# FFN weight units in 16-bit high and low parts: both parts as exact products of the FP4 code with a shortened scale and with the scale's rest

## The chip, the cores and the metric

One Trainium2 chip, all 8 cores, one launch. Each core computes 512 of the 4 x 1024 tokens: two cores share a batch entry, and each takes every other tile of 128 rows. The cores do not exchange data. The metric is the device time of the slowest core in microseconds (us).

## The reference

For each batch entry a tile of tokens goes through two branches that meet in a product:

```python
xn = _layernorm(x, axis=-1)
s = _L0_attn_ref(xn, Wqkv, bqkv, Wo, bo)          # 16 heads of 32, causal, ALiBi
g = _silu(_L0_ffn_ref(xn, gate_up_packed, gate_up_scales, down_packed, down_scales))
x = x + s * g
# in the FFN branch:
vals = _FP4_LUT[nib].reshape(out_f, in_p * 8)      # 0, .5, 1, 1.5, 2, 3, 4, 6 and their negatives
w = vals * repeat(scales.astype(float32).T, 128)   # one float16 scale for 128 inputs of an output
h = silu(x @ w_gate.T) * (x @ w_up.T)
y = h @ w_down.T;  y = y / sqrt(mean(y * y) + eps)
```

x is [4, 1024, 512] float32, the FFN is 512 to 2 x 1408 and back to 512. The FFN's weights come as 4-bit codes, eight in a 32-bit word.

## The kernel before

**Arithmetic.** TensorE works on 16-bit floats. A 32-bit value a is held as a high part (a rounded to 16 bits) and a low part (a minus the high part). A product takes three matmuls: high by high, high by low, low by high. So almost everything that TensorE reads is split first: ScalarE writes the high part, VectorE or GpSimd subtracts for the low part.

**Stages.** A prologue normalises eight token tiles (`x`), turns them, and computes value tiles (`v`, 8) and the first group of queries and keys (`qk`, 3 products). Then come 66 steps. Step s handles one query tile of one head, 16 heads by four tiles of widths 256, 1024, 512 and 768 keys: the scores of tile s + 2, the turned probabilities of tile s - 1, the products with values of tile s - 2. Between them `fill_plan` deals out 36 matmul pieces of other work by a budget of about eight matmuls a step: nine further q/k products, 11 gate and 11 up tiles of the FFN (12 matmuls each), and four output tiles `y` (33 each). After the steps the output projection, the gating and the residual follow.

**Who does what in a step.** ScalarE: `exponent` (line 871), high part of the turned probabilities (847), first reads of finished products. VectorE: `masked_max` (1058, over the scores, with a small read of the accumulator), low part of the probabilities (1009), second reads, `head_out`, `w_to_lo` (998, low part of a weight piece), and `decode` (1032 to 1045). GpSimd: low parts of q/k (565) and of the hidden values (602), `head_out` (590, 594), and the scaled FFN weights (577). SyncE issues every DMA, in its program's order: `load_heads(h)` copies a head's q and k into place, eight DMAs, and `turn_weights(d)` issues the DMA transpose of unit d. Every engine runs its list in order; semaphores connect the lists.

**FFN weights.** The codes of 128 inputs by up to four tiles of 128 outputs are one unit, 35 in all (unit d), in nine batches (six of gate and up, three of down; the sixth has two tiles a unit instead of four). Per batch `decode(k, half)` runs twice on VectorE, three instructions each: it turns the 4-bit codes into 8-bit floats by shifts and masks in the tile `code_bits`, which holds two batches. From them GpSimd's `dec_scaled(d)` multiplies codes by scales into 32-bit values in `staged`, which holds two units; ScalarE's `dec_to_hi(d)` (881) casts them to the high part in one of four row tiles (`dec_rows`, in `x_region`); VectorE's `dec_to_lo(d)` (1116) subtracts for the low part; SyncE's transpose turns the row tile into `wgu_sb` or, for the down batches, into the space of `wqkv_sb`. `dec_scaled(d)` waits for `dec_to_lo(d - 2)`.

**What sets the order.** The tables `bits_from` and `dec_from` give the steps of a batch's two unpackings and of its units (one a step): an unpacking of batch k comes at least four steps after that of k - 1 and after the last unit of k - 2. Units 0 to 3 belong to the prologue, whose order for ScalarE and TensorE is the list `PROLOGUE`. The first tile of a batch pair (`gate`, `weights_ready`) waits for the batch's transposes.

Of the kernel before, what the change touches and what calls it, by code (L numbers as in the profile page):

```python
# [17 lines left out]
ALU = mybir.AluOpType  # L18
# [7 lines left out]
P = 128  # L26
# [73 lines left out]
ROWS = 4  # L100
# [8 lines left out]
def gated_attention_ffn(nc, x, wqkv, colb_t, bv, wo, bo, gu_packed, gu_scales, dn_packed, dn_scales,  # L109
# [38 lines left out]
    for _, _, _, ng in batches:  # L148
# [6 lines left out]
                ("qk", 0), ("x", 6), ("x", 7), ("dec", 0), ("v", 4), ("dec", 1), ("qk", 1), ("dec", 2), ("qk", 2),  # L155
                ("v", 5), ("dec", 3), ("v", 6), ("v", 7)]
# [58 lines left out]
    LO_BY_DVE = [True for d in range(DECS)]  # L215
# [7 lines left out]
    with ExitStack() as ctx:  # L223
# [29 lines left out]
        staged = x_region[:, 2048:3072].rearrange("p (c n) -> p c n", c=2)  # L253
# [21 lines left out]
        scales_f32 = sb("scales_f32", [P, scale_at[-1]], F32)  # L275
# [58 lines left out]
        codes = sem("codes")  # L334
        scales_done = sem("scales_done")
        dec_made = sem("dec_made")
        dec_hi = sem("dec_hi")
        dec_lo = [sem("dec_lo_pool"), sem("dec_lo_dve")]
# [87 lines left out]
        def lo_made(d):  # L426

            return dec_lo[LO_BY_DVE[d]], sum(LO_BY_DVE[e] == LO_BY_DVE[d] for e in range(d + 1))

# [4 lines left out]
        def dec_blocks(d):  # L434

            k = batch_of[d]
            g = d - first_dec[k]
            _, _, no, ng = batches[k]
            made = code_bits[:, k % 2, 0:no * ng, :, :].bitcast(F8).rearrange("p (t g) q b -> p g t (q b)", g=ng)[:, g, :, 0:256:2]
            at = scale_at[k]  # L440
            scales = scales_f32[:, at:at + no * ng].rearrange("p (t g) -> p g t", g=ng)[:, g, :]
            return made, scales.unsqueeze(2).broadcast_to([P, no, P])
# [4 lines left out]
        def _(sp):  # L447
# [51 lines left out]
            def turn_weights(d):  # L499
# [7 lines left out]
                sp.wait_ge(*lo_made(d))  # L507
# [10 lines left out]
            turn_weights(0)  # L518
            turn_weights(1)
            load_heads(0)  # L520
            turn_weights(2)
            turn_weights(3)
            load_heads(1)
            for s in range(STEPS):
                if s % QT == 1 and s // QT + 2 < HEADS:
# [5 lines left out]
                    if h == HEADS - 2:  # L531

                        sp.wait_ge(dec_lo[0], LO_BY_DVE.count(False))
                        sp.wait_ge(dec_lo[1], LO_BY_DVE.count(True))
# [15 lines left out]
        def _(pool):  # L550
# [17 lines left out]
            def dec_scaled(d):  # L568

                pool.wait_ge(codes, batch_of[d] + 1)  # L570
                if d == 0:
                    pool.wait_ge(scales_done, 1)
                    pool.wait_ge(unit_full, unit["x", 5] + 1)
                if d >= 2:
                    pool.wait_ge(*lo_made(d - 2))
                made, scales = dec_blocks(d)
                nc.gpsimd.tensor_tensor(staged[:, d % 2, 0:dec_width(d)].rearrange("p (t n) -> p t n", n=P), made,  # L577
                                        scales, ALU.mult).then_inc(dec_made, 1)

            def dec_to_lo(d):  # L580
                pool.wait_ge(dec_hi, d + 1)
                nc.gpsimd.tensor_tensor(dec_rows_of(d, 1), staged[:, d % 2, 0:dec_width(d)], dec_rows_of(d, 0),
                                        ALU.subtract).then_inc(dec_lo[0], 1)
# [44 lines left out]
            nc.gpsimd.tensor_scalar(scales_f32[:, :], scales_in[:, :], DEC_SCALE, None, ALU.mult).then_inc(scales_done, 1)  # L628
            dec_scaled(0)
            dec_scaled(1)  # L630
            qk_to_lo(0)
            dec_scaled(2)
            qk_to_lo(1)
            dec_scaled(3)
            qk_to_lo(2)
# [629 lines left out]
```

## Time and profile before

| | us |
|---|---|
| runs of the kernel | 256.94, 258.49, 273.41 (median 258.49) |
| the profiled execution | 257.43 |
| its span, slowest core | 255.6 |
| spans of the eight cores | 253.1 to 255.6 |
| mean granted TensorE clock of the cores | 0.99 to 1.00 |
| TensorE, VectorE, ScalarE, GpSimd busy | 239.0, 207.5, 166.6, 108.2 |
| DMA read from and written to HBM | 9.58 MB, 1.05 MB |

The span runs from the first to the last instruction of the slowest core; the profiled execution's time is 1.8 us more. Rows of the profile read: line of the kernel, engine, operation, tile written <- tiles read, shape; then busy time, mean duration in ns, idle time before. A matmul's row is longer than the turn it takes, since matmuls are pipelined and their ends are modelled. Names: PE is TensorE, DVE VectorE, ACT ScalarE, POOL GpSimd, SPq the DMA queue of SyncE.

### The profile page before, as it was taken

How to read it: one execution, taken by the hardware profiler on the slowest of the kernel's cores; microseconds unless marked ns; L12 is line 12 of the kernel's file. 1: busy time of each engine (PE TensorE's matmuls, PEld its weight loads, DVE VectorE, ACT ScalarE, POOL GpSimd, SP SyncE). 2: the span in 40 equal slices, each digit the busy share in tenths (PEclk: the TensorE clock that was granted, in tenths of full speed). 3: DMA queues.
4: the chain of work that ended last, by engine and by line, in shares of the span. 5: the costliest groups of instructions: out<-in, count | busy, mean ns of one | idle time of the engine just before them, and what ended most of it. 6: DMA issues, size and time to landing. Idle time of an engine off the chain costs nothing.

```text
span 255.6 us, 5247 instructions; the slowest of 8 cores (253.1 to 255.6 us)
## 1 busy us (share of the span) xinstructions
PE 239.0 (93%) x1813; PEld 138.6 (54%) x1813; DVE 207.5 (81%) x448; ACT 166.6 (65%) x295; POOL 108.2 (42%) x122
## 2 busy tenths in 40 slices
PE   6889999599897988999999999999999999999993
PEld 2344444255563554566575655655666666666541
DVE  4669966658999999978989999999898668777245
ACT  2533565358897677867866896878676578678220
POOL 2016786105537362343540774626540340306683
PEclk9999999889999999999999999999999999999998
DMA  6998334426363636332463313574889320310004
GB/s 173 271 303 227 104 60 98 102 60 94 90 76 83 122 90 128 84 113 64 90 99 71 73 39 75 117 149 105 88 111 186 110 53 13 99 65 4 1 3 164
DMA packets 49803, 25.93 MB, mean 101 GB/s; under 512 B 38128, under 2 KB 44400, under 8 KB 49648
## 3 DMA queue, kind: packets, MB, share of 16 engines
q1 hardware_dynamic: 49776, 25.59, 45.8%
q8 instruction: 15, 0.25, 0.4%
q14 instruction: 12, 0.10, 0.1%
HBM read 9.58 MB, written 1.05 MB: 42 GB/s over the span
## 4 chain that ended last, share of the span: by engine, by line
PE 68%; DVE 16%; issue 6%; DMA 4%; ACT 3%; SPq 1%; DVEq 0%; ACTq 0%
PE work L677 40%; PE pt L669 12%; PE ops L764 5%; DVE pt_sb L1009 4%; PE longs L744 3%; DVE x_region L1116 3%; DMA h_region<-in_wqkv 3%; DVE scores_sb L1058 3%; PE longs L778 2%; PE shorts L744 2%; DMA wgu_sb<-x_region 1%; PE work L778 1%; PE shorts L778 1%; DVE code_bits L1040 1%; ACT tf L859 1%
## 5 line engine op out<-in xcount | busy, mean ns | idle before, releaser
L847 ACT ACTIVATE pt_sb<-pt 128x512 f16<-128x512 f32 (+1 forms) x96 | 46.9, 523 | 32.6 <-PE pt L669 32.2
L677 PE MATMUL work<-xT,wgu_sb 128*128 128x512 f16 x264 | 64.1, 384 | 2.7 <-DMA wgu_sb<-x_region 2.7
L1009 DVE SCALAR_TENSOR_TENSOR pt_sb<-pt,pt_sb 128x512 f16<-128x512 f32 (+1 forms) x96 | 54.6, 596 | 14.4 <-ACT pt_sb L847 14.1
L871 ACT ACTIVATE scores_sb<-scores_sb,mn 128x256 f32<-128x256 f32 (+1 forms) x64 | 53.1, 829 | 11.8 <-DVE mn L1058 11.4
L577 POOL TENSOR_TENSOR x_region<-code_bits,scales_f 128x512 f32<-128x512 fp8e5 (+1 forms) x35 | 36.6, 1052 | 28.5 <-DVE x_region L1116 25.1
L669 PE MATMUL pt<-ident,scores_sb 128*128 128x128 f32 x320 | 46.1, 274 | 0.9 <-DVE pt_sb L1009 0.6
L669 PEld LDWEIGHTS pt<-ident,scores_sb 128*128 128x128 f32 x320 | 37.1, 141 | 12.9 <-issue 5.3
L677 PEld LDWEIGHTS work<-xT,wgu_sb 128*128 128x128 f16 x264 | 24.2, 98 | 26.8 <-DVE vals L1074 3.1
L677 PE MATMUL work<-xT,wqkv_sb 128*128 128x512 f16 x144 | 34.2, 379 | 0.6 <-issue 0.6
L1058 DVE CUSTOM_DVE_ANT_0 scores_sb<-longs,dist 128x1024 f32<-128x1024 f32 (+1 forms) x32 | 34.6, 1082 | 0.0
L677 PE MATMUL work<-wqkv_sb,h_region 128*128 128x512 f16 x132 | 31.4, 379 | 0.0
L602 POOL TENSOR_TENSOR h_region<-th,h_region 128x512 f16<-128x512 f32 x11 | 13.0, 1183 | 43.2 <-ACT h_region L913 43.2
L764 PEld LDWEIGHTS ops<-vals,pt_sb 128*128 128x128 f16 x640 | 27.9, 97 | 4.6
L764 PE MATMUL ops<-vals,pt_sb 128*128 128x66 f16 x640 | 29.8, 193 | 0.0
L1116 DVE TENSOR_TENSOR x_region<-x_region 128x512 f16<-128x512 f32 (+1 forms) x35 | 27.6, 790 | 1.9 <-ACT x_region L881 1.9
L565 POOL TENSOR_TENSOR qk_nat<-tf,qk_nat 128x512 f16<-128x512 f32 x12 | 14.8, 1231 | 16.8 <-ACT qk_nat L866 16.8
L881 ACT CAST x_region<-x_region 128x512 f16<-128x512 f32 (+1 forms) x35 | 20.8, 594 | 0.9 <-POOL x_region L577 0.8
L677 PEld LDWEIGHTS work<-xT,wqkv_sb 128*128 128x128 f16 x144 | 13.3, 98 | 14.3 <-issue 0.8
L677 PE MATMUL work<-wqkv_sb,xT 128*128 128x512 f16 x84 | 18.9, 379 | 1.1 <-DVE xT L1007 1.1
L1058 DVE CUSTOM_DVE_ANT_0 scores_sb<-shorts,dist 128x256 f32<-128x256 f32 (+1 forms) x32 | 17.6, 548 | 2.9 <-PE shorts L744 2.9
L677 PEld LDWEIGHTS work<-wqkv_sb,h_region 128*128 128x128 f16 x132 | 12.0, 98 | 11.6
L744 PE MATMUL longs<-k,q 128*128 128x512 f16 x64 | 17.7, 359 | 0.3 <-DVE mn L1058 0.2
(79 smaller groups left out, 274.6 us busy)
## 6 DMA issues: line engine op xcount, KB each, us to landing
k<-qk_nat SPq DMA_DIRECT2D x64, 64.0 KB, 2.0
h_region<-in_wqkv SPq DMA_DIRECT2D x12, 256.0 KB, 8.4
q<-qk_nat SPq DMA_DIRECT2D x64, 32.0 KB, 1.8
x_region<-in_x SPq DMA_DIRECT2D x3, 512.0 KB, 9.4
x_region<-in_wo SPq DMA_DIRECT2D x1, 1024.0 KB, 7.4
x_region<-in_x SPq DMA_DIRECT2D x1, 1024.0 KB, 6.8
out<-x_region SPq DMA_DIRECT2D x4, 256.0 KB, 2.1
code_region<-in_gu_packed SPq DMA_DIRECT2D x1, 704.0 KB, 7.9
```

The costliest lines, as they stand in the source:

```text
L565: nc.gpsimd.tensor_tensor(qk_nat[:, buf, 1, cols], tf[:, i % 2, :], qk_nat[:, buf, 0, cols], ALU.subtract).then_inc(qk_lo, 1)
L577: nc.gpsimd.tensor_tensor(staged[:, d % 2, 0:dec_width(d)].rearrange("p (t n) -> p t n", n=P), made, scales, ALU.mult).then_inc(dec_made, 1)
L669: mm = nc.tensor.transpose(pt[u % 2][:, i * P:(i + 1) * P], source(i), ident[:, :])
L677: mm = nc.tensor.matmul(dst, *terms[i], start=(i == 0), stop=(i == n - 1))
L744: mm = nc.tensor.matmul(slots[s % 2][:, c:e], q4[:, h % 2, i * P:(i + 1) * P], k4[:, h % 2, c:e], start=True, stop=True)
L764: mm = nc.tensor.matmul(dst, pt_sb[:, place, c, b * P:(b + 1) * P], vals[:, t, h, :], start=(t == 0 and c == 0), stop=(t == 2 * i + 1 and ...
L847: nc.scalar.activation(dst, src, ACT.Copy, scale=scale).then_inc(unit_hi, 1)
L871: nc.scalar.activation(scores_of[n], scores_of[n], ACT.Exp, bias=mn[:, s % 4:s % 4 + 1], scale=-1.0).then_inc(exp_done, 1)
L881: nc.scalar.copy(dec_rows_of(d, 0), staged[:, d % 2, 0:dec_width(d)]).then_inc(dec_hi, 1)
L1009: nc.vector.scalar_tensor_tensor(out=dst, in0=src, scalar=scale, in1=hi, op0=ALU.mult, op1=ALU.subtract).then_inc(unit_lo, 1)
L1058: nc.vector.tensor_tensor_reduce(scores_of[n], slots[s % 2][:, 0:WIDTH[n]], dist[:, S - WIDTH[n]:S], -SLOPES[s // QT] / QK_SCALE ** 2, 3e3 ...
L1116: nc.vector.tensor_tensor(dec_rows_of(d, 1), staged[:, d % 2, 0:dec_width(d)], dec_rows_of(d, 0), ALU.subtract).then_inc(dec_lo[1], 1)
```

## The change

Scales are float16. `cut_scales` on VectorE clears the two lowest bits of each (`scales_cut`); GpSimd forms two 32-bit tables in `scales_f32`, the shortened scale and the rest (scale minus shortened scale), both times a power of two. A code has at most two significant bits, the shortened scale nine, the rest two; so code by shortened scale and code by rest are both exact in 16 bits, and their sum is the weight. The high part is now the first product and the low part the second: no 32-bit value is formed, nothing is rounded, and no subtraction is needed.

- `MAKER` names the engine of a unit: ScalarE for units 1 and 3, GpSimd for all others. On GpSimd one `tensor_tensor` writes both parts of a unit; on ScalarE there are eight activations of 128 columns, four tiles by two parts.
- `dec_scaled`, `dec_to_hi` and `dec_to_lo` and the tile `staged` are gone. There are eight row tiles instead of four (`ROWS`). A unit waits for its batch's codes and for the transpose of the unit eight before.
- On SyncE the transposes of units 0 to 3 stand together ahead of `load_heads(0)`; there remains one transpose a unit (two where a unit has two tiles). The load of `wo` waits for the last four units' transposes.
- In `PROLOGUE` the units come earlier for ScalarE; GpSimd makes units 0 and 2 and then the three q/k low parts, which stood between the units before.
- In a step GpSimd's unit stands behind the low parts and `head_out`; it stood ahead of them.
- The unpackings of batches 2 to 4 have a step more of distance to the units of k - 2. By the tables' rules the unpackings of batches 3, 4, 5, 6 and 8 come one step later (batch 3 at steps 7 and 9, 4 at 13 and 15, 5 at 17 and 19), those of 2 (steps 2 and 4) and 7 (33 and 35) stay; the units of batches 3, 6 and 8 come one step later too (13 to 16, 35 to 38, 45 to 47), the others stay.

```diff
@@ tables
-ROWS = 4
+ROWS = 8
-                ("qk", 0), ("x", 6), ("x", 7), ("dec", 0), ("v", 4), ("dec", 1), ("qk", 1), ("dec", 2), ("qk", 2),
-                ("v", 5), ("dec", 3), ("v", 6), ("v", 7)]
+                ("qk", 0), ("x", 6), ("x", 7), ("dec", 0), ("dec", 1), ("v", 4), ("dec", 2), ("dec", 3), ("qk", 1),
+                ("qk", 2), ("v", 5), ("v", 6), ("v", 7)]
-            bits_from[k] = max(bits_from[k - 1] + 4, dec_from[k - 2] + batches[k - 2][3], BITS_FROM)
+            bits_from[k] = max(bits_from[k - 1] + 4, dec_from[k - 2] + batches[k - 2][3] + (k < 5), BITS_FROM)
-    LO_BY_DVE = [True for d in range(DECS)]
+    MAKER = ['act' if d in (1, 3) else 'pool' for d in range(DECS)]
@@ common
+        def dec_free(engine, d):
+            engine.wait_ge(codes, batch_of[d] + 1)
+            engine.wait_ge(scales_done, 1)
+            if d >= ROWS:
+                engine.wait_ge(*dec_in(d - ROWS))
+            else:
+                engine.wait_ge(unit_full, unit["x", d] + 1)
@@ SyncE
-            turn_weights(0)
-            turn_weights(1)
+            for d in range(first_dec[1]):
+                turn_weights(d)
             load_heads(0)
-            turn_weights(2)
-            turn_weights(3)
             load_heads(1)
@@ GpSimd
-            def dec_scaled(d):
...
-                if d >= 2:
-                    pool.wait_ge(*lo_made(d - 2))
-                made, scales = dec_blocks(d)
-                nc.gpsimd.tensor_tensor(staged[:, d % 2, 0:dec_width(d)].rearrange("p (t n) -> p t n", n=P), made,
-                                        scales, ALU.mult).then_inc(dec_made, 1)
+            def make_dec(d):
+                dec_free(pool, d)
+                no = dec_width(d) // P
+                nc.gpsimd.tensor_tensor(
+                    dec_rows[d % ROWS][:, :, 0:dec_width(d)].rearrange("p c (t n) -> p c t n", n=P),
+                    dec_codes(d).unsqueeze(1).broadcast_to([P, 2, no, P]),
+                    dec_scales(d).unsqueeze(3).broadcast_to([P, 2, no, P]), ALU.mult).then_inc(dec_made["pool"], 1)
-            nc.gpsimd.tensor_scalar(scales_f32[:, :], scales_in[:, :], DEC_SCALE, None, ALU.mult).then_inc(scales_done, 1)
+            pool.wait_ge(scales_short, 1)
+            nc.gpsimd.tensor_scalar(scales_f32[:, 0, :], scales_cut[:, :], DEC_SCALE, None,
+                                    ALU.mult).then_inc(scales_short, 1)
+            nc.gpsimd.tensor_tensor(scales_f32[:, 1, :], scales_in[:, :], scales_cut[:, :],
+                                    ALU.subtract).then_inc(scales_short, 1)
+            pool.wait_ge(scales_short, 3)
+            nc.gpsimd.tensor_scalar(scales_f32[:, 1, :], scales_f32[:, 1, :], DEC_SCALE, None,
+                                    ALU.mult).then_inc(scales_done, 1)
@@ ScalarE
-            def dec_to_hi(d):
...
-                nc.scalar.copy(dec_rows_of(d, 0), staged[:, d % 2, 0:dec_width(d)]).then_inc(dec_hi, 1)
+            def make_dec(d):
+                dec_free(act, d)
+                for c in range(2):
+                    for n in range(dec_width(d) // P):
+                        mm = nc.scalar.activation(dec_rows_of(d, c)[:, n * P:(n + 1) * P], dec_codes(d)[:, n, :],
+                                                  ACT.Copy, scale=dec_scales(d)[:, c, n:n + 1])
+                mm.then_inc(dec_made["act"], 1)
@@ VectorE
-            def dec_to_lo(d):
-                dve.wait_ge(dec_hi, d + 1)
-                nc.vector.tensor_tensor(dec_rows_of(d, 1), staged[:, d % 2, 0:dec_width(d)], dec_rows_of(d, 0),
-                                        ALU.subtract).then_inc(dec_lo[1], 1)
+            def cut_scales():
+                dve.wait_ge(scales_loaded, 32)
+                nc.vector.tensor_scalar(scales_cut[:, :].bitcast(U32), scales_in[:, :].bitcast(U32), 0xFFFCFFFC, None,
+                                        ALU.bitwise_and).then_inc(scales_short, 1)
```

Line numbers differ between the two programs: the product on GpSimd is line 577 before and 586 now, the low part of q/k 565 and 580, of the hidden values 602 and 608, `head_out` 590, 594 and 596, 600.

GpSimd from step 3 to about step 10, before. A row of `x_region<-code_bits` is one unit (x2 are two in a row), `qk_nat` a q/k low part, `xo` the two instructions of `head_out`, `h_region` a low part of hidden values; the first of the units here is unit 7.

```order
L577 TENSOR_TENSOR x_region<-code_bits,scales_f 128x512
L565 TENSOR_TENSOR qk_nat<-tf,qk_nat 128x512
L590 TENSOR_TENSOR xo<-ored,rsum 128x4x32
L594 TENSOR_TENSOR xo<-xo,bv_sb 128x4x32
L577 TENSOR_TENSOR x_region<-code_bits,scales_f 128x512
L565 TENSOR_TENSOR qk_nat<-tf,qk_nat 128x512
L577 TENSOR_TENSOR x_region<-code_bits,scales_f 128x512
L602 TENSOR_TENSOR h_region<-th,h_region 128x512
L577 TENSOR_TENSOR x_region<-code_bits,scales_f 128x512
L590 TENSOR_TENSOR xo<-ored,rsum 128x4x32
L594 TENSOR_TENSOR xo<-xo,bv_sb 128x4x32
L577 TENSOR_TENSOR x_region<-code_bits,scales_f 128x512 x2
```

GpSimd over the same stretch, changed; the first two of the units here are units 6 and 7.

```order
L586 TENSOR_TENSOR x_region<-code_bits,scales_f 128x1024 x2
L580 TENSOR_TENSOR qk_nat<-tf,qk_nat 128x512
L596 TENSOR_TENSOR xo<-ored,rsum 128x4x32
L600 TENSOR_TENSOR xo<-xo,bv_sb 128x4x32
L580 TENSOR_TENSOR qk_nat<-tf,qk_nat 128x512
L586 TENSOR_TENSOR x_region<-code_bits,scales_f 128x1024
L608 TENSOR_TENSOR h_region<-th,h_region 128x512
L586 TENSOR_TENSOR x_region<-code_bits,scales_f 128x1024
L596 TENSOR_TENSOR xo<-ored,rsum 128x4x32
L600 TENSOR_TENSOR xo<-xo,bv_sb 128x4x32
L586 TENSOR_TENSOR x_region<-code_bits,scales_f 128x1024 x2
```

Each unit has twice the elements, stands behind the low parts and `head_out` of its step, and units 6 and 7, and 10 and 11, stand with nothing between them.

ScalarE in the prologue, before, from unit 0 on: `x_region` are the casts of units, `vals` the read of a value tile, `tf` and `qk_nat` a q/k product's read and high part, `wqkv_sb` a weight piece's high part.

```order
L881 CAST x_region<-x_region 128x512
L892 ACTIVATE vals<-work 128x16x32
L881 CAST x_region<-x_region 128x512
L859 ACTIVATE tf<-work,colb,col 128x512
L866 CAST qk_nat<-tf 128x512
L881 CAST x_region<-x_region 128x512
L859 ACTIVATE tf<-work,colb,col 128x512
L866 CAST qk_nat<-tf 128x512
L892 ACTIVATE vals<-work 128x16x32
```

ScalarE over the same stretch, changed.

```order
L887 ACTIVATE x_region<-code_bits,scales_f 128x128 x8
L900 ACTIVATE vals<-work 128x16x32
L887 ACTIVATE x_region<-code_bits,scales_f 128x128 x8
L868 ACTIVATE tf<-work,colb,col 128x512
L875 CAST qk_nat<-tf 128x512
L868 ACTIVATE tf<-work,colb,col 128x512
L875 CAST qk_nat<-tf 128x512
L900 ACTIVATE vals<-work 128x16x32
```

The first value tile's read (value tile 4) now has eight small instructions ahead of it, and the q/k reads have sixteen ahead of them; the casts of units 0 to 3 are gone.

## Rows read from the trace of the kernel before

**Rows 1.** Page, parts 1 and 5: busy us and shares; groups

```profile
PE 239.0 (93%) x1813; PEld 138.6 (54%) x1813; DVE 207.5 (81%) x448; ACT 166.6 (65%) x295; POOL 108.2 (42%) x122
...
L1116 DVE TENSOR_TENSOR x_region<-x_region 128x512 f16<-128x512 f32 (+1 forms) x35 | 27.6, 790 | 1.9 <-ACT x_region L881 1.9
...
L881 ACT CAST x_region<-x_region 128x512 f16<-128x512 f32 (+1 forms) x35 | 20.8, 594 | 0.9 <-POOL x_region L577 0.8
```

**Rows 2.** Busy us (instructions) of each engine by stretch, clock

```profile
core 2: us, PE busy (x) PEld busy (x) DVE busy (x) ACT busy (x) POOL busy (x), PEclk, DMA share, GB/s
...
45.00:58.40 13.40, 10.72 (x62) 5.70 (x61) 8.66 (x19) 6.23 (x11) 1.05 (x1) 0.87 0.37 82
58.40:103.50 45.10, 40.43 (x347) 23.77 (x344) 43.69 (x93) 36.52 (x64) 21.77 (x23) 1.00 0.56 99
103.50:145.40 41.90, 41.89 (x356) 26.21 (x355) 37.61 (x85) 31.00 (x56) 17.75 (x23) 1.00 0.38 82
145.40:161.00 15.60, 15.19 (x134) 8.99 (x133) 15.02 (x33) 12.95 (x24) 8.29 (x9) 1.00 0.33 70
```

**Rows 3.** TensorE's waits: who for whom, us, times, longest

```profile
PE shorts L744 <- DVE mn L1058: 3.9, 4, 1.6
PE work L677 <- DMA wgu_sb<-x_region: 2.7, 1, 2.7
```

**Rows 4.** Timeline of the prologue: start, us, engine, line, operation

```profile
32.41 0.60 ACT L892 ACTIVATE vals<-work 128x512 f16<-128x512 f32 x1
...
43.75 1.54 DVE L1116 TENSOR_TENSOR x_region<-x_region 128x512 f16<-128x512 f32 x1
...
48.54 3.02 PE L677 MATMUL work<-xT,wgu_sb 128*128 128x512 f16 x8 [2.68 <-DMA wgu_sb<-x_region]
49.03 0.08 DVE L1058 DVE_READ_ACCUMULATOR2_ANT mn<- 128x1 f32 x1
...
51.79 0.85 PE L744 MATMUL longs<-k,q 128*128 128x512 f16 x2
```

**Rows 5.** Timeline of TensorE: score blocks at steps 4 and 18

```profile
60.35 0.38 PE L744 MATMUL shorts<-k,q 128*128 128x512 f16 x1
...
105.22 0.27 PE L744 MATMUL shorts<-k,q 128*128 128x256 f16 x1
```

**Rows 6.** Chain of waits (start, us, what): four steps apart

```profile
116.93 0.87 PE pt L669 x8
117.80 1.73 PE work L677 x8
...
128.30 0.87 PE pt L669 x8
```

**Rows 7.** Groups by line and shape: busy us, mean ns

```profile
L847 ACT ACTIVATE pt_sb<-pt 128x512 f16<-128x512 f32 x64 | 36.4, 594 | 27.1 <-PE pt L669 26.9
...
L847 ACT ACTIVATE pt_sb<-pt 128x256 f16<-128x256 f32 x32 | 12.2, 380 | 5.6 <-PE pt L669 5.4
L1033 DVE TENSOR_SCALAR code_bits<-code_region 128x256 uint32<-128x256 uint32 x7 | 2.9, 417 | 0.0
...
L1037 DVE TENSOR_SCALAR code_bits<-code_region 128x256 uint32<-128x256 uint32 x7 | 3.6, 521 | 0.0
```

**Rows 8.** Line 1116 alone: busy us (count) in one stretch

```profile
58.40:103.50 45.10, 10.05 (x12) 1.00 0.56 99
```

**Rows 9.** Tile code_bits: ns min/median/max, first and last start

```profile
L577 POOL TENSOR_TENSOR x_region<-code_bits,scales_f x35: 617/1048/1530, 30.7 to 184.6; 128x512 f32<-128x512 fp8e5 x31, 128x256 f32<-128x256 fp8e5 x4
...
L1045 DVE TENSOR_SCALAR code_bits<-code_bits x9: 293/426/565, 30.1 to 171.8; 128x512 uint32<-128x512 uint32 x7, 128x256 uint32<-128x256 uint32 x1, 128x384 uint32<-128x384 uint32 x1
```

**Rows 10.** Timeline of GpSimd and VectorE around one unpacking

```profile
89.69 1.05 POOL L577 TENSOR_TENSOR x_region<-code_bits,scales_f 128x512 f32<-128x512 fp8e5 x1
89.76 1.13 DVE L1032 TENSOR_SCALAR raised<-code_region 128x256 uint32<-128x256 uint32 x1
...
90.81 0.28 DVE L1033 TENSOR_SCALAR code_bits<-code_region 128x256 uint32<-128x256 uint32 x1
```

More of the change, by code:

```diff
@@ L424, in dec_rows_of, with made, dec_in, dec_codes @@
             return dec_rows[d % ROWS][:, c, 0:dec_width(d)]
-        def lo_made(d):
-            return dec_lo[LO_BY_DVE[d]], sum(LO_BY_DVE[e] == LO_BY_DVE[d] for e in range(d + 1))
+        def made(d):
+            return dec_made[MAKER[d]], MAKER[:d + 1].count(MAKER[d])
         def turned_count(d):
             return 16 * sum(1 + (dec_width(e) < 4 * P) for e in range(d % ROWS, d + 1, ROWS))
-        def dec_blocks(d):
+        def dec_in(d):
+            return dec_turned[d % ROWS], turned_count(d)
+        def dec_codes(d):
             k = batch_of[d]
@@ L506, in turn_weights @@
                     sp.wait_ge(work_full, number["qk", 3 * GROUPS - 1] + 1)
-                sp.wait_ge(*lo_made(d))
+                sp.wait_ge(*made(d))
                 if kind == "gu" and no < 4:
@@ L531, in _ @@
                     if h == HEADS - 2:
-                        sp.wait_ge(dec_lo[0], LO_BY_DVE.count(False))
-                        sp.wait_ge(dec_lo[1], LO_BY_DVE.count(True))
+                        for d in range(DECS - ROWS // 2, DECS):
+                            sp.wait_ge(*dec_in(d))
                         sp.dma_start(wo_in, wo).then_inc(wo_loaded, 16)
@@ L627, in _ @@
             pool.wait_ge(scales_loaded, 32)
-            nc.gpsimd.tensor_scalar(scales_f32[:, :], scales_in[:, :], DEC_SCALE, None, ALU.mult).then_inc(scales_done, 1)
[L629 to L635, printed above, removed]
+            pool.wait_ge(scales_short, 1)
[6 more added lines that the diff above has]
+                                    ALU.mult).then_inc(scales_done, 1)
+            for d in range(first_dec[1]):
+                if MAKER[d] == "pool":
+                    make_dec(d)
+            for i in range(3):
+                qk_to_lo(i)
             pool.wait_ge(bias_in, 16)
@@ L638, in _ @@
             for s in range(LAST + 1):
-                if s - 1 in dec_at and not LO_BY_DVE[dec_at[s - 1]]:
-                    dec_to_lo(dec_at[s - 1])
-                if s + 1 in dec_at:
-                    dec_scaled(dec_at[s + 1])
                 for kind, i in ENDED[s]:
@@ L649, in _ @@
                     nc.gpsimd.tensor_scalar(bo_sb, bo_sb, V_SCALE * W_SCALE, None, ALU.mult).then_inc(bias_done, 1)
+                if s + 1 in dec_at and MAKER[dec_at[s + 1]] == "pool":
+                    make_dec(dec_at[s + 1])
                 if s in (LAST - 3, LAST - 2):
@@ L872, in exponent @@
                                      ).then_inc(exp_done, 1)
-            def dec_to_hi(d):
-                act.wait_ge(dec_made, d + 1)
-                if d >= ROWS:
-                    act.wait_ge(dec_turned[d % ROWS], turned_count(d - ROWS))
-                else:
-                    act.wait_ge(unit_full, unit["x", 3] + 1)
-                nc.scalar.copy(dec_rows_of(d, 0), staged[:, d % 2, 0:dec_width(d)]).then_inc(dec_hi, 1)
+            def make_dec(d):
[5 more added lines that the diff above has]
+                mm.then_inc(dec_made["act"], 1)
             def first_read(kind, i):
@@ L936, in _ @@
                 elif kind == "dec":
-                    dec_to_hi(i)
+                    if MAKER[i] == "act":
+                        make_dec(i)
                 else:
@@ L961, in _ @@
                     out_to_hi(OUT_STEP[s])
-                if s in dec_at:
-                    dec_to_hi(dec_at[s])
+                if s in dec_at and MAKER[dec_at[s]] == "act":
+                    make_dec(dec_at[s])
                 if s == LAST:
@@ L1026, in decode @@
                 if k >= 2:
-                    dve.wait_ge(dec_made, first_dec[k - 1])
+                    for maker in sorted(set(MAKER)):
+                        if maker in MAKER[:first_dec[k - 1]]:
+                            dve.wait_ge(dec_made[maker], MAKER[:first_dec[k - 1]].count(maker))
                 words = words.rearrange("p t (g w) -> p t g w", w=16)
@@ L1193, in _ @@
                     out_to_lo(OUT_STEP[s])
-                if s in dec_at and LO_BY_DVE[dec_at[s]]:
-                    dec_to_lo(dec_at[s])
                 if s == LAST:
```

33 lines of the change are left out of this document (12 added, 21 removed).

## The prediction

> **What bounds the kernel now.** I read the page first: TensorE is busy 93% of the span, VectorE 81%, ScalarE 65%, GpSimd 42% [rows 1]. A share over the span hides stages, so the busy time by stretch comes next [rows 2]. From 103.5 us on TensorE is practically never idle (41.89 of 41.90 us up to 145.40), and there nothing done on another engine can win time. Before that two stretches have room: 45.0 to 58.4 (10.72 busy of 13.40, clock 0.87) and 58.4 to 103.5 (40.43 of 45.10), where VectorE is busy 43.69 us, 97%. The list of waits names both causes: 3.9 us for the masked maximum (`masked_max`) and 2.7 us for the transposed FFN weights [rows 3].
>
> The first hole is one event. TensorE ends the projections near 45, does two score blocks, and waits for the transpose of FFN unit 3, whose rest VectorE subtracts from 43.75 to 45.29 only. Gate 0 starts at 48.54 [rows 4], and then at half clock: its eight matmuls and one score block take until 51.79, 0.43 us for one where a free stretch shows eight in 1.73, 0.216 each [rows 4, 6]. So hole and clock cost 2.7 + about 1.6 us.
>
> The second hole: step 4 starts at 60.35 and step 18 at 105.22, 44.9 us for 14 steps [rows 5]. Four undisturbed steps take 128.30 - 116.93 = 11.37 us [rows 6], so 14 take 39.8; steps 5 and 16 have four matmuls fewer in the plan (2 x 0.86), which leaves 38.1. These steps lose 6.8 us to VectorE. Of later stretches only 145.4 to 161 shows idle time worth a number, 0.41 us [rows 2]. A matmul's row is longer than its turn (0.38 against 0.22), so idle time is understated: 4.7 us stand for 6.8 in the full stretch. I put what the later steps lose at 1 to 2.5 us; the tail is untouched.
>
> **What the change removes.** VectorE loses 35 subtractions of 0.79 us, 27.6 us in all [rows 1]; 10.05 us of them (12) lie in the full stretch [rows 8]. ScalarE loses 35 casts of 0.59 us, 20.8 us [rows 1], hidden now except as a link in a chain. The staging buffer goes, and with it GpSimd's wait for VectorE's subtraction two units back.
>
> **What it adds.** GpSimd writes both parts of a unit in one product of 1024 elements per partition, 33 times; ScalarE writes units 1 and 3 in eight pieces of 128 each. No row shows 1024 elements. Of today's product 512 take 1.05 us as median, and the shortest of the four with 256 took 0.62 [rows 9]: 0.43 us for 256 more, so 1.05 + 2 x 0.43 = 1.91 us. Twice the whole row would be 2.1, the upper end; the lower is 1.05, if writing 16 bits were free of the element rate. I take 1.9. (The Trainium skill, GPSIMD Engine Reference, section 3.1, counts 2.6 cycles an element for two inputs in fp32; that is an estimate of 2.2 us plus dispatch, 2.4 us. The trace's 1.05 us for 512 of these mixed types is below that rate; by the page the sum below would be about 2.5 us worse.) GpSimd goes from 108.2 to about 108 + 33 x 0.9 = 138 us, in the full stretch from 21.8 to about 34 (twelve of 1.9 for eleven of 1.05) of some 41: not a bound by itself. Consumers have room: the plan makes a unit two to ten steps ahead of the tile that reads it, and the three later unpackings use one step (2.8 us) of that.
>
> ScalarE's pieces: 512 from PSUM take 0.594, 256 take 0.380 [rows 7], so 128 about 0.28; sixteen are 4.5 us, eight of them ahead of the read of value tile 4, which it did at 32.41 [rows 4]. With them the read comes near 34.5, its second half on VectorE near 35.3; the third q/k product needs that bank at about 34.9. I charge 0.9 us of lateness for TensorE up to 46.1, for this and for the three scale instructions on GpSimd, one of them there today, that meet the first unpacking.
>
> **Prologue.** All four units are made near 37 us and turned before 43, so gate 0 finds its weights. Then the limit of step 1 is the second masked maximum, which ended at 49.11 [rows 4]. VectorE has four subtractions less ahead of it, but TensorE is 0.9 late, and two weight splits meet GpSimd's units 4 and 5, which no longer wait: I leave it at 49.1. Step 1 began at 51.79, so the gain is 2.7 us. Ends: 1.5 (head 0's q and k land 1 us later, since the third q/k rest now stands behind two long products on GpSimd) and 3.5.
>
> **The full stretch.** VectorE without the subtractions has 43.69 - 10.05 = 33.6 us of work in 38.1, a slack of 4.5 us. If nothing else changed, the 6.8 us would come back nearly whole. But VectorE is blocked by GpSimd. The row to learn: an unpacking instruction of 0.28 us starts at 89.76 and takes 1.13; GpSimd's product ran from 89.69 to 90.74; the next one takes 0.28 [rows 10]. On average the seven of a form take 0.42 and 0.52 instead of 0.28 [rows 7], while the nine that read back the bits (line 1045) reach 0.565 at most, at a median of 0.426 [rows 9]. Reads from PSUM show nothing of the kind. About 25 instructions of steps 2 to 18 work from SBUF to SBUF: 21 of the unpacking, four weight splits. By chance alone one would meet GpSimd in 34/41 of cases and lose on average 0.85 us, 0.7 each. Before, chance would give 48% (21.77 of 45.10) x 0.53 = 0.25 us for each; the rows show 0.14 and 0.24 for two forms and nearly nothing for a third, about half, because GpSimd's product often started when VectorE released it. That order goes: in the order of the changed program the products of units 6 and 7 and of 10 and 11 stand back to back (14 and 15 too), and the unpackings of steps 4 and 15 fall on such pairs. So between 0.35 and 0.7 for each, 9 to 17 us; I take 10.5, of which I take 1.5 as paid already. Added work 9, slack 4.5: a loss of 4.5 to 5 stays instead of 6.8. Gain 2 us, ends +6 and -4.
>
> **After step 18.** TensorE hides nearly everything; VectorE loses 17 us of subtractions and gains perhaps 8 of blocking. Of 1 to 2.5 us lost there now I count 0.3 back, ends +1.5 and -1.5. Sum: 2.7 + 2 + 0.3 = 5.0 us, from the profiled execution's 257.43 (span 255.6 and 1.8 around it): **252.4**. The median of the runs shown, 258.49, is 1.1 above that execution, the lowest 256.94; I give 252.5.
>
> **Rivals.** *The blocking stays at half of chance or below.* For it: the measured surcharge of before. Against: products are twice as long and start freely. Then the stretch gives 5 to 6, the later steps 1: 257.4 - 2.7 - 5.3 - 0.9 = 248.5. Chance 0.27.
>
> *Given back in full.* Surcharge of 13 us in the stretch, loss as before: only the prologue's gain, less some later blocking: 256. Chance 0.21.
>
> *Slower.* The two engines take turns strictly: each of three unpacking instructions waits for a whole 1.9 us product, and VectorE carries the sum into its maximum. From 17 us of surcharge the stretch costs 4 more than now, later steps 1.5, and with a product of 2.5 us more: 257.4 - 1.5 + 5.5 = 261. It decides from about 16 us of surcharge (33.6 + 14.4 = 48 against 44.9 now). For it: the 1.13 us row. Chance 0.12. (The Trainium skill, SBUF — State Buffer, section Who interferes with whom, states this rule: the port pair shared by VectorE and GpSimd is an exclusive lock, and whoever comes later fully blocks for the other's whole instruction. By that rule, the trace agrees: 1.13 us against 0.28.)
>
> Forecast 0.40. Clearly faster (over 2%, about what a measurement of this kernel can tell from no change) are the second case and half of the first; slower only the last. The range 248 to 258.5 leaves out the outer part of the best case and of the worst.
>
> **What would show it.** Prologue: no wait of TensorE for wgu_sb, no clock dip after 48 us, step 1 at 49.1. Product: 1.9 us. Blocking: unpacking rows with means of 0.6 to 1.0 us, single ones of 2. Step 4 to step 18: 42 to 43 us (38 to 39 in the better rival, over 47 in the worst). Wrong if the product takes over 2.3 us, if SyncE's transposes stand behind a late GpSimd, or if q and k of the first heads come later than 47 us.

## The result, and the profile after

| | before | changed |
|---|---|---|
| median (lowest to highest), us | 257.54 (256.94 to 258.49) | 266.52 (265.93 to 266.81) |
| profiled execution, its span | 257.43, 255.6 | 266.59, 264.8 |
| spans of the eight cores | 253.1 to 255.6 | 260.1 to 264.8 |
| mean granted clock | 0.99 to 1.00 | 0.97 to 0.99 |

The changed kernel is slower: ratio 1.034 (95% interval 1.030 to 1.039), where the forecast was 252.5 us and the range ended at 258.5. In a few runs of several kernels some cores show a lower granted clock and the time is 16 to 39 us longer (273.41 us in the kernel before); all medians here and below leave these runs out.

Page of the changed kernel, parts 1, 2 and 5, against [rows 1]:

```profile
PE 242.9 (92%) x1813; PEld 141.0 (53%) x1813; DVE 198.4 (75%) x414; ACT 153.9 (58%) x276; POOL 130.6 (49%) x122
...
PEclk9999999999997799799999999998999999999998
...
L586 POOL TENSOR_TENSOR x_region<-code_bits,scales_f 128x1024 f16<-128x1024 fp8e5 (+1 forms) x33 | 60.9, 1858 | 1.3 <-DVE code_bits L1056 1.2
```

All removed work is gone (DVE has 34 instructions fewer, ACT 19), and the product takes the 1.86 us of the estimate. But VectorE was relieved of 27.6 us of subtractions and is only 9.1 us less busy. The strip of the clock (slices of 6.62 us) has dips in slices 13, 14 and 17 (from 79.4 and 105.9 us) and 28 (from 178.8), none of them foreseen. TensorE's waits, against [rows 3]:

```profile
PE longs L753 <- DVE mn L1069: 11.6, 6, 3.8
PE shorts L753 <- DVE mn L1069: 1.7, 1, 1.7
```

The wait for `wgu_sb` (2.7 us) is gone, and that for the masked maximum has gone from 4.1 us (3.9 of it for `shorts`) to 13.3, the longest one from 1.6 to 3.8. The stretches, against [rows 2] (same columns; 56.30 and 109.30 are the starts of steps 4 and 18 here):

```profile
45.00:56.30 11.30, 11.06 (x76) 6.03 (x76) 9.07 (x21) 7.51 (x13) 2.25 (x2) 1.00 0.31 77
56.30:109.30 53.00, 43.41 (x334) 25.43 (x333) 44.88 (x85) 30.57 (x52) 31.42 (x25) 0.91 0.42 79
109.30:150.00 40.70, 40.70 (x359) 26.20 (x358) 29.74 (x68) 26.85 (x47) 19.57 (x19) 1.00 0.40 88
150.00:182.00 32.00, 27.98 (x224) 16.51 (x223) 27.77 (x58) 19.46 (x34) 19.82 (x17) 0.95 0.39 83
```

The prologue gained as wanted. The stretch of steps 4 to 18 took 53.0 us instead of 44.9 [rows 5], with 9.6 us of TensorE idle and the clock at 0.91. And 150 to 182, where the same steps had 0.55 us idle before, now has 4.0 us idle.

**Balance of the slowest cores.** Up to step 4: 60.35 to 56.30, 4.05 us gained (over all eight cores the median start of step 4 went from 59.56 to 56.09, 3.5 us). Steps 4 to 18: 44.87 to 53.04, 8.2 lost. Steps 18 to 48: 85.78 to 90.79, 5.0 lost. Sum +9.1, and the spans differ by 9.2.

**One collision in full.** Timeline of step 9 and what follows, VectorE, GpSimd and TensorE (start, us, engine, line, operation, idle before):

```profile
76.61 1.91 POOL L586 TENSOR_TENSOR x_region<-code_bits,scales_f 128x1024 f16<-128x1024 fp8e5 x1
76.63 2.44 DVE L1007 SCALAR_TENSOR_TENSOR wqkv_sb<-h_region,wqkv_sb 128x512 f16<-128x512 f32 x1
...
78.48 0.85 POOL L596 TENSOR_TENSOR xo<-ored,rsum 128x128 f32<-128x128 f32 x1
...
78.99 0.48 DVE L1048 TENSOR_SCALAR code_bits<-code_region 128x256 uint32<-128x256 uint32 x1
...
79.40 0.45 POOL L600 TENSOR_TENSOR xo<-xo,bv_sb 128x128 f32<-128x128 f32 x1
79.51 0.63 DVE L1051 SCALAR_TENSOR_TENSOR code_bits<-code_region,code_bits 128x256 uint32<-128x256 uint32 x1
79.81 4.14 POOL L586 TENSOR_TENSOR x_region<-code_bits,scales_f 128x1024 f16<-128x1024 fp8e5 x2
80.17 2.02 DVE L1056 TENSOR_SCALAR code_bits<-code_bits 128x512 uint32<-128x512 uint32 x1
82.11 0.95 DVE L1069 CUSTOM_DVE_ANT_0 scores_sb<-longs,dist 128x768 f32<-128x768 f32 x1
...
83.12 1.03 PE L753 MATMUL longs<-k,q 128*128 128x512 f16 x2 [3.81 <-DVE mn L1069]
...
85.69 3.52 PE L686 MATMUL work<-xT,wgu_sb 128*128 128x512 f16 x8
```

Read it from the top. GpSimd has just ended a low part of hidden values, and nothing in its list has to wait now: a product, `head_out`'s two small instructions (VectorE writes their input until 76.71, while the product runs), and behind them two more products. VectorE has four SBUF-to-SBUF instructions in a row: a weight split and three of the unpacking. The two lists interleave one by one. The weight split takes 2.44 us (0.68 undisturbed, at 74.68 in the same trace), the last unpacking instruction 2.02 (0.43 undisturbed, at 42.12). The four together take 5.57 us where 0.68 + 0.28 + 0.43 + 0.43 = 1.82 is their work: 3.75 us of surcharge, 3.35 of it from the two that met a long product, and the masked maximum behind them is late by that much. TensorE waits 3.81 us. Then it runs at the lower of its two levels, 1.2 instead of 2.4 GHz (the granted clock is 0.50 from 83.1 to 85.7 us): eight matmuls take 3.52 us instead of 1.89 (at 74.59 in this trace). TensorE's steps 10 and 11 last from 76.31 to 89.05, 12.7 us, where undisturbed steps of their widths take 5.9 (2.83 and 3.08). Wait and clock together thus cost 6.8 us there, almost half of what steps 4 to 18 lose (15.2 us against undisturbed steps of the same widths; before, 7.0).

The unpacking rows by shape (busy us, mean ns; seven full batches, 0.28 undisturbed for 1043, 1044 and 1048, 0.43 for 1051 and 1056):

```profile
L1007 DVE SCALAR_TENSOR_TENSOR wqkv_sb<-h_region,wqkv_sb 128x512 f16<-128x512 f32 x12 | 10.8, 913 | 1.3 <-ACT wqkv_sb L849 1.3
...
L1051 DVE SCALAR_TENSOR_TENSOR code_bits<-code_region,code_bits 128x256 uint32<-128x256 uint32 x7 | 7.2, 1030 | 0.2
...
L1056 DVE TENSOR_SCALAR code_bits<-code_bits 128x512 uint32<-128x512 uint32 x7 | 5.3, 757 | 0.2
```

The later loss has the same form, at the unpacking of the last batch (timeline):

```profile
170.51 5.67 POOL L586 TENSOR_TENSOR x_region<-code_bits,scales_f 128x1024 f16<-128x1024 fp8e5 x3
...
172.56 1.85 DVE L1043 TENSOR_SCALAR raised<-code_region 128x192 uint32<-128x192 uint32 x1 [0.65 <-POOL x_region L586]
...
174.34 1.96 DVE L1044 TENSOR_SCALAR code_bits<-code_region 128x192 uint32<-128x192 uint32 x1
...
177.89 0.82 PE L753 MATMUL longs<-k,q 128*128 128x512 f16 x2 [2.36 <-DVE mn L1069]
```

Three products in a row meet two instructions of 0.28 us or less, and each of these takes as long as a product; the first also waits 0.65 us for one of them, which reads the codes of the batch that it overwrites. The other place is the unpacking of batch 6 at 148.4 us, where three instructions take 1.12, 1.15 and 1.15 us beside products of 512 and TensorE waits 1.47.

### The profile page after: what moved, and what is told of

Same layout as the page of the kernel before. It is cut to its first block, busy times and chain, and to the rows that moved or that the text cites. A ratio compares the mean times of both kernels' runs of the same rounds, so it can differ in the third digit from the quotient of the medians.

```text
span 264.8 us, 5164 instructions; the slowest of 8 cores (260.1 to 264.8 us)
## 1 busy us (share of the span) xinstructions
PE 242.9 (92%) x1813; PEld 141.0 (53%) x1813; DVE 198.4 (75%) x414; ACT 153.9 (58%) x276; POOL 130.6 (49%) x122
## 3 DMA queue, kind: packets, MB, share of 16 engines
HBM read 9.58 MB, written 1.05 MB: 40 GB/s over the span
## 4 chain that ended last, share of the span: by engine, by line
PE 65%; DVE 11%; issue 9%; ACT 4%; POOL 4%; DMA 4%; SPq 3%; DVEq 0%; POOLq 0%; ACTq 0%
PE work L686 37%; PE pt L678 12%; PE ops L773 5%; PE longs L753 4%; DMA h_region<-in_wqkv 3%; POOL x_region L586 3%; DVE code_bits L1051 2%; PE longs L787 2%; DVE scores_sb L1069 2%; PE shorts L753 2%; DVE code_bits L1048 1%; DVE wqkv_sb L1007 1%; DVE code_bits L1044 1%; ACT pt_sb L856 1%; DVE pt_sb L1018 1%
## 5 line engine op out<-in xcount | busy, mean ns | idle before, releaser
L1018 DVE SCALAR_TENSOR_TENSOR pt_sb<-pt,pt_sb 128x512 f16<-128x512 f32 (+1 forms) x96 | 54.8, 597 | 34.2 <-ACT pt_sb L856 33.6
L686 PE MATMUL work<-xT,wgu_sb 128*128 128x512 f16 x264 | 66.2, 393 | 0.0
L586 POOL TENSOR_TENSOR x_region<-code_bits,scales_f 128x1024 f16<-128x1024 fp8e5 (+1 forms) x33 | 60.9, 1858 | 1.3 <-DVE code_bits L1056 1.2
L678 PEld LDWEIGHTS pt<-ident,scores_sb 128*128 128x128 f32 x320 | 37.9, 142 | 12.9 <-issue 4.5
L686 PEld LDWEIGHTS work<-xT,wgu_sb 128*128 128x128 f16 x264 | 24.9, 101 | 25.3 <-issue 3.7
L686 PE MATMUL work<-xT,wqkv_sb 128*128 128x512 f16 x144 | 35.1, 385 | 0.6 <-issue 0.6
L773 PEld LDWEIGHTS ops<-vals,pt_sb 128*128 128x128 f16 x640 | 28.8, 99 | 4.6
L773 PE MATMUL ops<-vals,pt_sb 128*128 128x66 f16 x640 | 30.6, 195 | 0.0
L753 PE MATMUL longs<-k,q 128*128 128x512 f16 x64 | 18.2, 367 | 11.6 <-DVE mn L1069 11.6
L580 POOL TENSOR_TENSOR qk_nat<-tf,qk_nat 128x512 f16<-128x512 f32 x12 | 14.2, 1183 | 24.8 <-ACT qk_nat L875 24.8
L596 POOL TENSOR_TENSOR xo<-ored,rsum 128x128 f32<-128x128 f32 x16 | 7.3, 457 | 22.3 <-DVE ored L1078 22.2
L686 PEld LDWEIGHTS work<-wqkv_sb,h_region 128*128 128x128 f16 x132 | 12.0, 98 | 11.6
L686 PEld LDWEIGHTS work<-wqkv_sb,xT 128*128 128x128 f16 x84 | 8.1, 98 | 11.0 <-issue 1.3
## 6 DMA issues: line engine op xcount, KB each, us to landing
h_region<-in_wqkv SPq DMA_DIRECT2D x12, 256.0 KB, 8.1
out<-x_region SPq DMA_DIRECT2D x4, 256.0 KB, 2.1
```

The costliest lines, as they stand in the source:

```text
L580: nc.gpsimd.tensor_tensor(qk_nat[:, buf, 1, cols], tf[:, i % 2, :], qk_nat[:, buf, 0, cols], ALU.subtract).then_inc(qk_lo, 1)
L586: nc.gpsimd.tensor_tensor(dec_rows[d % ROWS][:, :, 0:dec_width(d)].rearrange("p c (t n) -> p c t n", n=P), dec_codes(d).unsqueeze(1).broad ...
L596: nc.gpsimd.tensor_tensor(place, ored[:, :, :], rsum[:, :].unsqueeze(2).broadcast_to([P, QT, DH]), ALU.mult).then_inc(o_norm, 1)
L678: mm = nc.tensor.transpose(pt[u % 2][:, i * P:(i + 1) * P], source(i), ident[:, :])
L686: mm = nc.tensor.matmul(dst, *terms[i], start=(i == 0), stop=(i == n - 1))
L753: mm = nc.tensor.matmul(slots[s % 2][:, c:e], q4[:, h % 2, i * P:(i + 1) * P], k4[:, h % 2, c:e], start=True, stop=True)
```

## The experiments

**The theory after the result:** the time is lost where VectorE's SBUF-to-SBUF instructions and GpSimd's product alternate, and the surcharge goes with the length of the product. **Rivals:** the later unpackings in themselves; the product's place in GpSimd's order; or the new prologue.

### One product of 1024, or two of 512

```diff
-  tensor_tensor(both parts of the unit, 1024 columns)
+  for c in range(2): tensor_tensor(part c, 512 columns)
```

> The changed kernel with one edit: GpSimd writes a unit's two parts by two products of 512 elements instead of one of 1024. The amount of GpSimd's work stays (60.9 us, some 62 with the second start), the length of one instruction halves to about 0.95 us. Theory (VectorE is blocked to the end of the one GpSimd instruction in flight): a blocked unpacking instruction waits 0.95 us at most instead of 1.9, though it may meet more of them; the waits of TensorE for the masked maximum (13.3 us) fall to about half, the dips of the clock behind the 2 to 4 us waits go, time 257 to 261 us. Rival (GpSimd's total work counts, not the length of one): 266 us as the changed kernel.

Measured: 259.00 us, ratio to the kernel before 1.010 (1.006 to 1.014), so about 7 us better than the changed kernel, though GpSimd has more to do:

```profile
L587 POOL TENSOR_TENSOR x_region<-code_bits,scales_f 128x512 f16<-128x512 fp8e5 (+1 forms) x66 | 67.2, 1045 | 1.3 <-DVE code_bits L1057 1.1
```

TensorE's waits:

```profile
PE longs L754 <- DVE mn L1070: 7.2, 6, 2.0
PE shorts L754 <- DVE mn L1070: 1.6, 1, 1.6
```

Six waits for `longs` as in the changed kernel, but 7.2 us instead of 11.6. With `shorts` the waits fall from 13.3 to 8.8 us, by a third and not by the half expected, and one dip of the clock is left, behind the wait at step 9's unpacking (2.02 us now). For these 7 us GpSimd's total load is not the cause (136.5 us busy here, 130.6 there); the length of the single instruction is.

### The product all but gone

```diff
-  tensor_tensor(both parts, 1024 columns)
+  from unit 8 on: tensor_tensor(8 columns of each part)
```

Left out: nearly all of the weights from unit 8 on.

> The changed kernel with the suspected cost taken away: from unit 8 on GpSimd's product writes 8 columns of each part instead of 512, so those weights are not computed (the output is not the reference's); semaphores, transposes, unpackings and order stay. Theory (VectorE is blocked by the length of the products): TensorE's waits for the maximum fall under 2 us, steps 4 to 18 take under 42 us instead of 53, time 246 to 251 us. Rival (the loss comes from the order, the moved unpackings or SyncE's list): 260 us or more.

Measured: 249.67 us, ratio 0.971 (0.968 to 0.973). Steps 4 to 18 take 41.6 us (98.13 - 56.55). The row of the small product:

```profile
L592 POOL TENSOR_TENSOR x_region<-code_bits,scales_f 128x16 f16<-128x16 fp8e5 x27 | 6.2, 242 | 0.0
```

So with all of VectorE's and SyncE's work in the changed order and only GpSimd's time taken out, about 17 us come back. VectorE has slack when GpSimd's products are out of the way. Not all of the stretch's loss is gone: 41.6 us are 3.7 more than undisturbed steps take. Units 4 to 7 are still long products here, and TensorE's wait of 1.7 us at step 6 is that of the changed kernel.

### The new prologue alone

The kernel before, with units 0 to 3 made as in the changed kernel (same order, same engines) and all later units by the old way.

> The kernel before with only the prologue's part of the change: units 0 to 3 as exact products in the new order (GpSimd 0 and 2, ScalarE 1 and 3), all later units by the 32-bit product, the cast and VectorE's subtraction at the steps of before. Theory (the change gains about 3.5 us up to step 4 and loses it and more to blocked unpackings later): 254 to 255 us, that is 3 to 4 us under the kernel before. Rival (what the prologue gains is given back in the full stretch, since VectorE is the limit there from step 4 on): 257 to 258 us.

Measured: 254.79 us, ratio 0.991 (0.988 to 0.995). Step 4 starts at 56.75, step 18 at 101.62: 44.87 us, as before, with the waits of before:

```profile
PE shorts L780 <- DVE mn L1103: 3.9, 4, 1.6
```

The prologue is a gain, 2.2 us of the time (0.0086 x 257), and has no part in the loss.

### The later unpackings undone

```diff
-  dec_from[k - 2] + batches[k - 2][3] + (k < 5)
+  dec_from[k - 2] + batches[k - 2][3]
```

> The changed kernel with the unpackings' extra step taken out, so all unpackings and units stand at the steps of before. Theory (the length of a product counts, not this place): collisions fall elsewhere, 264 to 269 us. Rival (the later unpackings cause the loss, since they now fall on the pairs of products): back to 255 to 260 us.

The edit puts the unpackings of five batches (3, 4, 5, 6 and 8) and the units of three (3, 6 and 8) back by a step. Measured: 261.42 us, ratio 1.017 (1.014 to 1.019), between the two expectations; steps 4 to 18 take 48.2 us (105.65 - 57.46). Both missed: 5.1 us of the loss do hang on the later steps, more than my theory held, but without them the kernel is still slower than before. The waits move, and the longest is 2.8 us instead of 3.8:

```profile
PE shorts L753 <- DVE mn L1069: 9.2, 4, 2.8
PE longs L753 <- DVE mn L1069: 1.9, 2, 1.3
```

### The product ahead of the step's other GpSimd work

```diff
+  make_dec(dec_at[s + 1])   # first in the step
   ... step's items, head_out ...
-  make_dec(dec_at[s + 1])   # last in the step
```

> The changed kernel with GpSimd's product of 1024 elements ahead of the low parts and head_out of its step, where it stood before. Theory (VectorE's unpacking stands right behind its own head_out, which releases two GpSimd instructions and behind them the product; ahead of them the product would run while VectorE reads PSUM): 259 to 264 us, waits of TensorE for the maximum under 10 us. Rival (the place does not matter, only the number of long products): 265 to 268 us.

Measured: 263.91 us, ratio 1.026 (1.024 to 1.027), at the upper end of the first expectation; waits for `longs` 10.7 us in 7, where under 10 were expected, and the longest is still 3.8. It gains 2.6 us over the changed kernel: the place matters a little.

### Half of each unit on ScalarE

From unit 4 on GpSimd writes the high part (512 columns, once) and ScalarE the low part (four activations of 128).

```diff
-  MAKER = ['act' if d in (1, 3) else 'pool' ...]
+  MAKER = ['both' if d >= first_dec[1] else 'act' if d in (1, 3) else 'pool' ...]
```

> The changed kernel, but from unit 4 on GpSimd writes only the high part (one product of 512 elements, about 0.95 us) and ScalarE the low part (four activations of 128, about 1.2 us, at the step where its cast stood). GpSimd's product is then as short as before and VectorE still has no subtraction. Theory: TensorE's waits for the maximum fall below 3 us, the prologue's 3.5 us stay gained: 249 to 253 us, faster than both kernels. Rival (ScalarE becomes late by 31 x 0.6 us more work than with its cast and delays the turned probabilities): 256 to 260 us.

Measured: 256.27 us, ratio 0.996 (0.994 to 0.999). That is about 10 us better than the changed kernel, but 3.3 above the top of what I expected, and inside the range of the rival (a late ScalarE). The trace speaks against that rival: TensorE's waits name VectorE (4.8 us in 5 for `longs`, the longest 2.1), and ScalarE stands nowhere among those of 0.2 us or more. Step 9 told why (timeline):

```profile
77.01 1.05 POOL L591 TENSOR_TENSOR x_region<-code_bits,scales_f 128x512 f16<-128x512 fp8e5 x1
77.03 1.57 DVE L1017 SCALAR_TENSOR_TENSOR wqkv_sb<-h_region,wqkv_sb 128x512 f16<-128x512 f32 x1
...
79.36 2.42 POOL L591 TENSOR_TENSOR x_region<-code_bits,scales_f 128x512 f16<-128x512 fp8e5 x2
...
79.71 1.15 DVE L1066 TENSOR_SCALAR code_bits<-code_bits 128x512 uint32<-128x512 uint32 x1
...
81.80 0.61 PE L763 MATMUL longs<-k,q 128*128 128x512 f16 x2 [2.09 <-DVE mn L1079]
...
83.80 3.18 PE L696 MATMUL work<-xT,wgu_sb 128*128 128x512 f16 x8
```

It is the same collision at the same step with a product half as long: a wait of 2.09 us is left, and half clock after it. It is the table that puts the second unpacking of batch 3 on step 9, behind VectorE's `head_out` and a weight split, where GpSimd has products and its own part of `head_out` to do. So the next run joined the two edits.

### Half on ScalarE, and the later unpackings undone

> e3 (GpSimd the high part, ScalarE the low part, the product behind the step's other work) with the unpackings at the steps of before; that is e7 without the product's place ahead. If e7's gain over e3 (6.7 us) is the tables': 249 to 251 us; if it is the product's place: 254 to 257 us. I expect the larger share with the tables, 251 to 253 us, since the step of table took 5 us off the changed kernel and the place 2.6.

Measured: 249.68 us, ratio 0.971 (0.966 to 0.976), as expected if the table carries the gain and below the 251 to 253 I had settled on; steps 4 to 18 in 42.2 us. ScalarE does here what it did in the run before, so its added work did not hold that one back. **This version beats both kernels**, by 16.8 and 7.6 us (257.29 for the kernel before in these runs). The same unpacking, now on step 8 (timeline), and TensorE's waits:

```profile
74.05 0.29 DVE L1058 TENSOR_SCALAR code_bits<-code_region 128x256 uint32<-128x256 uint32 x1
...
74.38 0.43 DVE L1061 SCALAR_TENSOR_TENSOR code_bits<-code_region,code_bits 128x256 uint32<-128x256 uint32 x1
74.84 0.43 DVE L1066 TENSOR_SCALAR code_bits<-code_bits 128x512 uint32<-128x512 uint32 x1
```

```profile
PE shorts L763 <- DVE mn L1079: 2.2, 3, 1.3
```

The three instructions that took 0.48 + 0.63 + 2.02 us take 0.29 + 0.43 + 0.43, since GpSimd has nothing at that moment.

### The remaining corners

The same with the product ahead: both engines and not later,

> The kernel of e3 (GpSimd the high part, ScalarE the low part) with the product ahead of the step's other work and the unpackings at the steps of before. Theory: the collisions at step 9 (a weight split and three unpacking instructions against product, two of head_out, product) thin out, 252 to 255 us, faster than both kernels. Rival (it is ScalarE's added work that holds e3 back): 256 to 258 us as e3.

249.59 us, ratio 0.971 (0.969 to 0.974), better than the 252 to 255 expected. Both engines, ahead, unpackings later as in the change,

> e7 with the unpackings later again, as in the changed kernel; GpSimd the high part, ScalarE the low part, the product ahead. If the tables carry e7's gain over e3: 253 to 256 us; if the place carries it: 249 to 251 us. I expect 253 to 255 us.

255.96 us, ratio 0.994 (0.991 to 0.996): in the range for the tables as the cause, 1 us above my own 253 to 255. And one product of 1024, ahead, not later,

> The changed kernel with one product of 1024 as it is, but ahead of the step's other work and with the unpackings at the steps of before: e7 with the long product. Theory (the length counts, the two orders only set how often it meets an unpacking): 257 to 261 us, 8 us or more over e7. Rival (the two orders alone make the difference): 250 to 253 us.

262.25 us, ratio 1.021 (1.012 to 1.029), 1 us above the first expectation and far from the rival's. That completes a table of medians in us:

| | later, behind | later, ahead | not later, behind | not later, ahead |
|---|---|---|---|---|
| one product of 1024 on GpSimd | 266.5 (the change) | 263.9 | 261.4 | 262.3 |
| 512 on GpSimd, 4 x 128 on ScalarE | 256.3 | 256.0 | 249.7 | 249.6 |

Down a column the difference is 8 to 13 us: half the product on ScalarE gains that much in every order. The later unpackings cost 5.1, 1.7, 6.6 and 6.4 us (long product behind and ahead, short product behind and ahead). The place of the product is worth 0.3 or less with the short product and 2.6 with the long one and later unpackings; without these the two places can't be told apart (260.82 to 262.23 us behind, 261.87 to 263.92 ahead, four and three runs). What the table doesn't separate is how much of the lower row comes from shorter instructions and how much from less GpSimd work; the two products of 512 say about 7 of the 10 us of the first column for the length alone. A split of the unpacking's three instructions over several steps was not tried.

## Why the prediction was wrong

**Right.** The prologue: no wait for `wgu_sb`, no dip of the clock after 48 us; step 1 began at 47.99 (49.1 foretold), and the gain is 3.5 us by the eight cores' median start of step 4 and 2.2 alone on the whole time, where 2.7 was foretold. I charged 0.9 us of lateness that didn't come: ScalarE's pieces took 0.305 us (0.28 foretold) and value tile 4 was read at 33.19 instead of 34.5. The product took 1.86 us (1.9 foretold).

Also right, though the time was wrong, is the sum of the blocking. VectorE's busy time from step 4 to 18 in the changed kernel, once for all instructions on `code_bits` and once for the weight splits (line 1007):

```profile
56.30:109.30 53.00, 14.65 (x15) 0.91 0.42 79
56.30:109.30 53.00, 4.47 (x4) 0.91 0.42 79
```

Undisturbed these 19 would take 5.35 us (0.22 to 0.43 each, by shape) and 2.72 us (0.68 each). The surcharge is about 11 us where I took 10.5, and VectorE is busy 44.88 us where I had 33.6 + 10.5 = 44.1. (There is some luck in that: fewer instructions than the 25 I counted pay more each.) From step 18 to 48 it is 7 us, where the prediction says "perhaps 8".

**The step that failed: "Added work 9, slack 4.5: a loss of 4.5 to 5 stays instead of 6.8."** It sets the surcharge of 14 steps against the slack of 14 steps, as if a delay at one step could be paid from the room of another. The loss did not fall from 7 to 5 but rose to 15 us, with VectorE idle for 8.1 of the 53.0 us. TensorE waits for the maximum of a certain step, and the surcharge comes in runs: both engines work through lists, and once two such lists touch, each VectorE instruction waits for one GpSimd instruction and each GpSimd instruction for one of VectorE. At step 9 this is 3.75 us in one place, where my 0.42 for each gave 1.7 for four. Four such places give TensorE waits of 1.65, 1.61, 3.81 and 2.13 us, 9.2 together.

That the place decides and not the sum is shown by two pairs of runs, each with the same instructions on every engine. With the unpackings at their old steps the long product costs VectorE no less (11.4 us of surcharge from step 4 to 18, 11.1 in the changed kernel), and the stretch takes 48.2 instead of 53.0 us. With half the product on ScalarE it is 5.1 us at the old steps and 4.0 at the later ones, and the stretch takes 42.2 and 46.3.

I had the 1.13 us row [rows 10] and the rule of taking turns, and gave it 0.12 as the case *Slower*. Its direction came out, but not its sum: it asked for 17 us of surcharge and turned slower only from 16, and its 261 us was 5.5 too low. (The Trainium skill, SBUF — State Buffer, section Who interferes with whom, says that the later of the two engines blocks for the other's whole instruction; by that rule, the trace agrees: 2.44 us beside a product of 1.91.)

**A term that was missing.** I counted a late maximum at its lateness. Behind the long waits TensorE came back at half clock: 3.81 us of wait cost 6.8. The second time in the stretch is the wait of 2.13 us:

```profile
104.70 0.50 PE L753 MATMUL longs<-k,q 128*128 128x512 f16 x2 [2.13 <-DVE mn L1069]
...
106.00 1.84 PE L686 MATMUL work<-xT,wqkv_sb 128*128 128x512 f16 x4
```

The steps behind these two waits took 5.94 and 4.64 us, 2.9 and 2.0 more than undisturbed ones. These 4.9 us are what the stretch's granted clock of 0.91 stands for, and with the waits' 9.2 they make 14.1 of the 15.2 us. The prediction had seen the same in its own trace, 2.68 us of wait and half clock behind it [rows 4], used it as a gain for the prologue, and didn't ask whether the full stretch could come to that point too. Before the change the longest wait for a maximum was 1.6 us, and no dip followed.

**An edit costed at nothing.** "... the three later unpackings use one step (2.8 us) of that" (three in the full stretch, five in all) spoke of the consumers' room only. The step to which an unpacking moved was not looked up on the other engine: on 9 instead of 8 it meets a product and `head_out`. The later steps cost 5 to 7 us in three of the four pairs above.

**After step 18** I wrote 0.3 us back; 5.0 were lost, by the same alternation at the unpackings of batch 6 (148.4 us) and of the last batch (the 5.67 us row of three products). "TensorE hides nearly everything" held before, where no product was longer than 1.53 us.

## What to carry to other kernels

Work moved from VectorE to GpSimd comes back to VectorE as blocking. GpSimd's busy share can give the sum of that, as here (10.5 us foretold, 11 measured), but not where it falls: in a run of SBUF-to-SBUF instructions on VectorE each can pay the length of a GpSimd instruction, and the one that waits at the end of the run is late by all of it. So look up, step by step, which instructions of the two lists can run at the same moment; cut long GpSimd instructions (two of 512 beat one of 1024 by about 7 us though they are 6 us more work), give part of them to ScalarE, and put VectorE's runs where GpSimd is empty. And price a wait of TensorE by what it does to the clock behind it, when a trace of the kernel shows a wait of that length.

## What the runs showed that I had not expected

- GpSimd is held up as well: its 128x128 product beside VectorE's weight split took 0.85 us at 78.48, and 0.40 at 169.61, where VectorE works from PSUM. The two engines pass each other one instruction at a time.
- A GpSimd product of fp8 codes by float32 scales with 16-bit output took 0.24 us for 16 elements a partition, 1.05 for 512, 1.86 for 1024, and the same 512 with 32-bit output 1.05 [rows 9]: in these rows the output's width makes no difference, the element count does.
- ScalarE took 2.44 us for eight pieces of 128 columns, and 1.27 for four; making the low part there raised its busy time from 153.9 to 183.4 us (both parts of units 1 and 3 are its own in all of these kernels), and the longest of TensorE's waits for ScalarE in the two fastest full kernels is 0.9 us.
- Waits of about 2 us already had slow matmuls behind them: eight took 3.18 us behind 2.09, the next eight behind 2.02 (two products of 512) 2.32, and 2.60 behind 2.36 (changed kernel, 179.71). Behind 1.65 us at step 6 four took 1.03, as elsewhere at 2.4 GHz.
